# A fused convolution, recurrence and expert kernel: new order of work on four engines, router bias on VectorE, first expert scale on ScalarE, twelve idle products

## The edit

1. All four compute engines get new orders of the same items, in the three parts of the loop. In the middle part TensorE turns the router weights (`weights_turn`) and does the first two expert pairs directly behind `gate_last`, the mix products 0 to 5 stand together, and product 8 stands ahead of `l2_pair(2)`. VectorE takes the router's maximum first and the gatings 0 to 5 in one row.
2. `recurrence_weights` becomes `lag_products` and `input_turns(cc)`. They are called only in iteration 1, so only from the filling order: there the lag products still stand first, and the turns of the input matrices stand behind `gate_last` and `mix_product(0)`. The lag products go to bank B_T.
3. VectorE's tables, one block in iteration 1 and one in iteration 2 before, are separate items: lag and input weights in iteration 1, output weights, rotation table and norm factors in iteration 2. The copies to `ct` stand ahead of the powers.
4. The first batch norm's factor is no longer multiplied into `w_l1` (a product of 128x512 on TensorE, four diagonals and one multiplication on VectorE are gone); ScalarE applies it as the `scale` of the Relu of `hidden`.
5. The router's bias is no longer added by a second TensorE product in each iteration. It is spread to 56 partitions once, and VectorE adds it in an operation of 56x16 in each iteration.
6. Twelve products of 128x64 whose results nobody reads stand ahead of TensorE's first wait for the constants.

```diff
...
@@ -749,7 +753,8 @@
                         after(act, l1_done, dd, 8, k + 1)
                         after(act, l2_done, dd - 1, 8, k + 1)
                         g = bank[g_bank(q, G_TILES.index(("l1", k)))][:, 0:TOK]
-                        nc.scalar.activation(z1[:, k, :], g, ACT.Relu, bias=c1col[:, k // 2:k // 2 + 1])\
+                        nc.scalar.activation(z1[:, k, :], g, ACT.Relu, bias=c1col[:, k // 2:k // 2 + 1],
+                                             scale=acol[:, 0, k // 2:k // 2 + 1])\
                             .then_inc(z1_ready, 1)
 
                 def normalised_again():
...
@@ -904,6 +909,11 @@
             V.tensor_scalar(small[:, 24:25], exps[:, 0:1], -1.0, None, ALU.mult)
             link(V.tensor_scalar(small[:, 25:26], exps[:, 0:1], -float(T), None, ALU.mult))
             exp_of(mags[:], small[:, 24:26], 2)
+            dve.wait_ge(ct_turned, 1)
+            V.tensor_copy(ct[:, 0, :], bank[2][:, 0:C])
+            V.tensor_copy(ct[:, 2, :], bank[2][:, C:2 * C])
+            V.tensor_scalar(ct[:, 1, :], bank[2][:, C:2 * C], -1.0, None, ALU.mult).then_inc(ct_ready, 1)
+            dve.wait_ge(ct_ready, 1)
             dve.wait_ge(ssm_in, 16 * loads["ssm"])
             dve.wait_ge(trig_ready, 1)
 
...
@@ -1000,7 +1005,7 @@
             def lag_weights():
 
                 dve.wait_ge(lag_made, 1)
-                V.tensor_copy(w_lag[:], bank[B_HO][:, 0:T * C].rearrange("p (k c) -> p k c", k=T))
+                V.tensor_copy(w_lag[:], bank[B_T][:, 0:T * C].rearrange("p (k c) -> p k c", k=T)).then_inc(lag_copied, 1)
 
             def chunk_input_weights():
 
@@ -1021,8 +1026,8 @@
                 dve.wait_ge(bnpow_ready, 1)
                 link(V.tensor_tensor(acol[:], acol[:], pcol[:, 6:8], ALU.mult))
                 dve.wait_ge(consts_in, 16 * loads["consts"])
-                for k in range(2 * NQ):
-                    V.tensor_scalar(adiag[:, k, :], ident, acol[:, k // NQ, k % NQ:k % NQ + 1], None, ALU.mult)
+                for k in range(NQ):
+                    V.tensor_scalar(adiag[:, k, :], ident, acol[:, 1, k:k + 1], None, ALU.mult)
 
                 pv = pcol[:, 0:6].rearrange("p (l v) q -> p v l q", v=3)
                 link(V.tensor_tensor(pv[:, 0], pv[:, 0], pv[:, 1], ALU.subtract))
@@ -1045,20 +1050,12 @@
             def expert_factors():
 
                 dve.wait_ge(cst_made, 1)
+                V.tensor_copy(br_all[:].rearrange("p r e -> p (r e)"), bank[B_HO][0:WW, C:C + 2 * NE])
                 for k, hf in enumerate(halves):
                     V.tensor_scalar(w_cst[:, hf], bank[B_HO][0:32, 0:C], pmask[:, k:k + 1], None, ALU.mult)
-                dve.wait_ge(arow_made, 2)
+                dve.wait_ge(arow_made, 1)
                 V.tensor_tensor(w_l2[:].rearrange("p q k -> p (q k)"), w_l2[:].rearrange("p q k -> p (q k)"),
-                                bank[B_FY][:], ALU.mult)
-                V.tensor_tensor(w_l1[:], w_l1[:], bank[B_M][:], ALU.mult).then_inc(factors_made, 1)
-
-            def recurrence_tables():
-
-                chunk_input_weights()
-                output_weights()
-                rotation_table()
-
-            between = {1: recurrence_tables, 2: batch_norm_factors}
+                                bank[B_FY][:], ALU.mult).then_inc(factors_made, 1)
 
             def centre(ln, s):
 
...
@@ -1115,9 +1112,11 @@
                     if valid(dd):
                         lg = bank[B_M][0:WW, 0:16].rearrange("p (r e) -> p r e", r=2)
                         after(dve, rt_done, dd)
-                        V.tensor_reduce(lmax[:], lg, AX_X, ALU.max).then_inc(lmax_ready, 1)
+                        V.tensor_tensor(lgb[:], lg, br_all[:], ALU.add).then_inc(lgb_ready, 1)
+                        after(dve, lgb_ready, dd)
+                        V.tensor_reduce(lmax[:], lgb[:], AX_X, ALU.max).then_inc(lmax_ready, 1)
                         after(dve, lmax_ready, dd)
-                        V.tensor_tensor(lsub[:].rearrange("p (r e) -> p r e", r=2), lg, middle(lmax[:], 2, NE), ALU.subtract)\
+                        V.tensor_tensor(lsub[:].rearrange("p (r e) -> p r e", r=2), lgb[:], middle(lmax[:], 2, NE), ALU.subtract)\
                             .then_inc(lsub_ready, 1)
 
                 def softmax_sum():
...
@@ -1164,9 +1163,25 @@
                         after(dve, ft_done[1], y - 2)
                         V.tensor_tensor(h2[:, r, :], bank[B_FY][:, 0:TOK], h[:, r, :], ALU.add).then_inc(h2_ready, 1)
 
-                def between_weights():
-                    if isinstance(it, int) and it in between:
-                        between[it]()
+                def lag_weights_once():
+                    if isinstance(it, int) and it == 1:
+                        lag_weights()
+
+                def input_weights_once():
+                    if isinstance(it, int) and it == 1:
+                        chunk_input_weights()
+
+                def rotation_table_once():
+                    if isinstance(it, int) and it == 2:
+                        rotation_table()
+
+                def output_weights_once():
+                    if isinstance(it, int) and it == 2:
+                        output_weights()
+
+                def norm_factors_once():
+                    if isinstance(it, int) and it == 2:
+                        batch_norm_factors()
 
                 def carry():
...
@@ -1368,12 +1399,12 @@
             ins.then_inc(ct_turned, 1)
             pe.wait_ge(conv_low, 1)
 
-            def recurrence_weights():
+            def lag_products():
 
                 pe.wait_ge(g_ready, 1)
                 pe.wait_ge(ct_ready, 1)
                 for k in range(T):
-                    o = bank[B_HO][:, C * k:C * k + C]
+                    o = bank[B_T][:, C * k:C * k + C]
                     for cc in range(2):
                         lags = g_in[:, cc, T - 1 - k:T + 1 - k, :].rearrange("p k c -> p (k c)")
                         ins = mm(o, lags, ct[:, cc, :], cc == 0, cc == 1 and k > 1)
@@ -1381,12 +1412,14 @@
                         ins = mm(o, d_raw[:, 1 - k:3 - k, :].rearrange("p a c -> p (a c)"), ident[0:C, 0:C], False, True)
                 ins.then_inc(lag_made, 1)
 
-                for cc in range(2):
-                    for k in range(T // 2):
-                        ins = nc.tensor.transpose(bank[G_TURNED[cc]][:, NS * k:NS * k + NS],
-                                                  g_in[:, cc, 2 * k:2 * k + 2, :].rearrange("p k c -> p (k c)"), ident)
-                    ins.then_inc(win_turned, 1)
-                pe.wait_ge(gate_low, 1)
+            def input_turns(cc):
+
+                if cc == 1:
+                    pe.wait_ge(lag_copied, 1)
+                for k in range(T // 2):
+                    ins = nc.tensor.transpose(bank[G_TURNED[cc]][:, NS * k:NS * k + NS],
+                                              g_in[:, cc, 2 * k:2 * k + 2, :].rearrange("p k c -> p (k c)"), ident)
+                ins.then_inc(win_turned, 1)
 
             def batch_norm_columns():
 
@@ -1401,12 +1434,11 @@
                 after(pe, h_ready, 1)
                 for qq in range(NQ):
                     mm(bank[B_HO][0:32, 0:C], c2m[:, qq, :], w_l3[:, 0, qq, :], qq == 0, False)
-                mm(bank[B_HO][0:32, 0:C], dup8, bo_raw[:], False, True).then_inc(cst_made, 1)
+                mm(bank[B_HO][0:32, 0:C], dup8, bo_raw[:], False, True)
+                mm(bank[B_HO][0:WW, C:C + 2 * NE], ones_row[:, 0:WW], br_row[:].rearrange("p r e -> p (r e)")).then_inc(cst_made, 1)
 
                 after(pe, h1_ready, 2)
-                mm(bank[B_FY][:], onesq[:], adiag[:, NQ:2 * NQ, :]).then_inc(arow_made, 1)
-                after(pe, xn_ready[0], 0)
-                mm(bank[B_M][:], onesq[:], adiag[:, 0:NQ, :]).then_inc(arow_made, 1)
+                mm(bank[B_FY][:], onesq[:], adiag[:, 0:NQ, :]).then_inc(arow_made, 1)
 
             def free_bank(it, q, idx):
 
...
@@ -1432,10 +1464,21 @@
                 c, a, b, y, dd, f = it, it - 1, it - 2, it - 3, it - 4, it - 5
                 r = (q + 1) % 2
 
+                def lag_products_once():
+                    if isinstance(it, int) and it == 1:
+                        lag_products()
+
+                def input_turns_once(cc):
+                    if isinstance(it, int) and it == 1:
+                        input_turns(cc)
+
                 def gate_pair(k):
                     if valid(a):
                         if k == 0:
                             after(pe, h1lo_ready, a)
+                            if isinstance(it, int) and it == 1:
+                                pe.wait_ge(gate_low, 1)
+                                pe.wait_ge(ct_ready, 1)
                         o = free_pair(it, q, k)
                         for n, (w, x) in enumerate(((w_gate_hi, h1_hi), (w_gate_lo, h1_hi), (w_gate_hi, h1_lo))):
                             for par, rows in enumerate(halves):
@@ -1486,9 +1529,7 @@
 
                     if valid(dd):
```

(165 more changed lines are left out.)

233 lines of the change are left out of this document (54 added, 179 removed).

## What the kernel has to compute

```python
t = unfold3x3(x)                                    # [8, 3136, 576]
h1 = relu(t @ W1 + b1)                              # 64 wide
s = sigmoid(h1 @ W2 + b2)                           # 576 wide
h = (t * s) @ W3 + b3                               # 64 wide

u = layernorm(h) @ (B_re + i B_im).T * exp(gamma)   # linear recurrence, 128 complex states
state[l] = A * state[l-1] + u[l]                    # A = exp(-exp(nu) + i exp(theta)); restarted for
h = h + real(state @ C.T) + layernorm(h) @ D.T      # each image, computed in the reference by FFT

xn = layernorm(h)
w = softmax(mean(xn, axis=0) @ Wr + br)             # 8 experts, weights per position
y = relu(bn1(xn @ W1e + b1e)); y = relu(bn2(y @ W2e + b2e)); y = y @ Woe + boe
h = h + sum over experts of w_e * y_e
```

## Baseline

| what | value |
|---|---|
| median of 3 runs | 876.56 us (876.38 to 876.68) |
| profiled execution | 876.82 us, span 874.8 us |
| TensorE busy (PE) | 830.6 us, 95% of the span |
| VectorE busy (DVE) | 699.8 us, 80% |
| ScalarE busy (ACT) | 458.7 us, 52% |
| GpSimd busy (POOL) | 350.8 us, 40% |

### Profiler output for the unedited kernel

One profiled execution on the slowest core, in us unless ns is written; L12 is line 12 of the kernel. 1 busy time (PEld: TensorE's weight loads), 2 busy tenths in 40 slices (PEclk: granted clock), 3 DMA queues, 4 the chain that ended last, 5 costly groups with the idle time before them and its releaser, 6 DMA issues.

```text
span 874.8 us, 20408 instructions
## 1 busy us (share of the span) xinstructions
PE 830.6 (95%) x6593; PEld 489.4 (56%) x6593; DVE 699.8 (80%) x1477; ACT 458.7 (52%) x891; POOL 350.8 (40%) x346
## 2 busy tenths in 40 slices
PE   2778899999999999999999999999999999999986
PEld 1545555665566556655665565555665565655542
DVE  6598887888788878887788778877887787878973
ACT  4344554656465646564555465555555555555433
POOL 4244444334433443344334433443344433433320
PEclk9799999999999999999999999999999999999999
DMA  6312112210221022202220222022201220100000
GB/s 133 79 22 46 30 32 53 54 35 19 52 52 37 15 52 52 44 8 52 52 47 12 46 52 52 11 42 52 52 12 40 52 52 11 45 10 12 12 12 21
DMA packets 131417, 34.21 MB, mean 39 GB/s; under 512 B 124559, under 2 KB 131255, under 8 KB 131383
## 3 DMA queue, kind: packets, MB, share of 16 engines
q1 hardware_dynamic: 129318, 33.18, 17.9%
q10 hardware_dynamic: 2064, 0.60, 0.4%
HBM read 27.33 MB, written 6.42 MB: 39 GB/s over the span
## 4 chain that ended last, share of the span: by engine, by line
PE 86%; DVE 8%; issue 2%; POOL 1%; ACT 1%; ACTq 1%; DMA 0%; DVEq 0%; POOLq 0%
PE bank L1361 78%; PE bank L1473 4%; PE bank L1481 3%; DVE gated L1109 2%; PE bank L1500 1%; PE bank L1532 1%; ACT gate L698 1%; DVE z L1025 0%; DVE w_st L997 0%; POOL rstd L539 0%; DVE z L1206 0%; ACTq L620 0%; DMA w_convC<-in_L_tok_W_dram 0%; DVE hsum L1068 0%; DVE ssum L1077 0%
## 5 line engine op out<-in xcount | busy, mean ns | idle before, releaser
L698 ACT ACTIVATE gate<-bank,b2col 128x448 f32<-128x448 f32 x252 | 146.1, 636 | 149.3 <-PE bank L1361 137.7
L752 ACT ACTIVATE z<-bank,c1col 128x448 f32<-128x448 f32 x224 | 129.2, 638 | 131.5 <-PE bank L1361 131.5
L1361 PE MATMUL bank<-z,w_l 64*64 64x448 f32 (+1 forms) x1344 | 192.2, 552 | 2.2 <-DVE z L1188 1.6
L1188 DVE SCALAR_TENSOR_TENSOR z<-bank,nc2col,wbs 128x448 f32<-128x448 f32 x224 | 140.7, 677 | 43.4 <-PE bank L1361 43.3
L1361 PEld LDWEIGHTS bank<-z,w_l 64*64 64x64 f32 (+1 forms) x1344 | 56.6, 133 | 88.2 <-issue 71.9
L1361 PE MATMUL bank<-xn,w_l 64*64 64x448 f32 x896 | 102.5, 545 | 0.9 <-ACT z L752 0.6
L1109 DVE SCALAR_TENSOR_TENSOR gated<-gate,xa 128x448 f32<-128x448 f32 x162 | 98.5, 631 | 2.8 <-ACT gate L698 2.4
L533 POOL TENSOR_TENSOR rstd<-varr,halfpow 112x8 f32<-112x8 f32 x28 | 47.4, 1694 | 119.2 <-DVE varr L1084 119.2
L1361 PE MATMUL bank<-gated,w_mixA 128*64 128x448 f32 x448 | 95.2, 545 | 0.0
L546 POOL TENSOR_TENSOR h2c<-h,csts 128x448 f32<-128x448 f32 x28 | 32.0, 1142 | 142.4 <-ACT csts L723 142.4
L1361 PE MATMUL bank<-h_hi,w_gate_hi 64*128 64x448 f32 (+1 forms) x252 | 58.6, 418 | 4.8 <-ACT gate L698 4.5
(11 more groups left out here) (225 smaller groups left out, 1613.6 us busy)
## 6 DMA issues: line engine op xcount, KB each, us to landing
out_dram<-ostage SPq DMA_DIRECT2D x56, 112.0 KB
xa<-in_x_dram SPq DMA_DIRECT2D x54, 112.0 KB, 2.9
xc<-in_x_dram SPq DMA_DIRECT2D x52, 112.0 KB, 2.8
xc<-in_x_dram SPq DMA_DIRECT2D x52, 110.0 KB, 2.8
xb<-in_x_dram SPq DMA_DIRECT2D x52, 110.0 KB, 2.8
z<-in_x_dram SPq DMA_DIRECT2D x4, 112.0 KB, 3.1
z<-in_x_dram SPq DMA_DIRECT2D x4, 110.0 KB, 3.2
w2raw<-in_L_tok_W_dram ACTq DMA_DIRECT2D x2, 144.0 KB, 3.1
```

The source lines that it names most:

```text
L698: nc.scalar.activation(gate[:, k % 4, :], g, ACT.Tanh, bias=b2col[:, k:k + 1], scale=0.5)\
L752: nc.scalar.activation(z1[:, k, :], g, ACT.Relu, bias=c1col[:, k // 2:k // 2 + 1])\
L1188: V.scalar_tensor_tensor(z2[:, k, :].rearrange("p (b x) -> p b x", b=NB), g.rearrange("p (b x) -> p b x", b=NB), nc2col[:, k % 2, k // 2:k ...
L1361: return nc.tensor.matmul(dst, lhsT, rhs, start=start, stop=stop, skip_group_check=True)
```

## Timing with the edit

New time over old: 0.998, so close to no change.

The changed kernel takes 875.25 us (median of 12 runs, 873.77 to 876.33) against 876.6 us before (12 runs); the ratio is 0.998, with a 95% interval of 0.9971 to 0.9988. It is 1.4 us faster, where 9.5 us were forecast. The change to the profile is much larger than the change to the time.

A forecast was written before the change was run, and what follows sets the result against it. TensorE was taken to bound the middle, and a chain of waits through VectorE's tables the start. From 876.6 us, 5.6 for the bias product and 3.9 for the start were subtracted, giving 867.1 us; range 859 to 876.

The forecast's parts named there:

- The start: First iterations, until about 90 us: less VectorE work in the chain and fuller TensorE idle time were to give 3.9 us.
- the 2.3 us in the sum: Start: half of the eight diagonals (3.43 us) and the multiplication of w_l (0.60 us) leave the chain of waits.
- spreading the tables over two iterations: Start: VectorE's tables in two iterations should fill another 1 to 2 us of TensorE's idle time.
- The bias product: Each iteration: removing the router's bias product from TensorE saves 0.20 us, 5.6 us over 28; VectorE's addition fits its idle time.
- The wait that the prediction named as its main risk: Router turn behind the last gate waits 0.5 us for wtok in 28 iterations, 14 us, giving 881 us; slower had chance 0.15.
- a new order can only add waits: Middle, 100 to 780 us: TensorE is always busy, so only work taken off it can shorten the kernel.
- The idle products: Before the first wait for constants: twelve products run while TensorE has nothing else to do; no separate gain was given.
- the nothing that was forecast: End of the kernel: the change was taken to give no gain there.

## Afterwards

### Why the prediction was wrong

The prediction was 867 us: 5.6 us less for the router's bias product, 3.9 us less for the start. Measured were 875.25 us against 876.6.

**The start, which made the outcome.** It was forecast to give 3.9 us: less work in VectorE's tables, and tables spread over two iterations that would fill TensorE's idle time. Measured, the loop begins 6.6 us later (159.04 against 152.41 us). This is the main cause: with the orders of the first six iterations put back on all four engines, and all else left changed, the kernel took 867.73 us, 7.5 us less than the changed one. The saving of work was real, but smaller than the 2.3 us in the sum: with the old orders of the start it left the loop beginning 1.8 us earlier than before (150.57 us). The four diagonals that remained took 2.65 us there where eight had taken 3.43, as GpSimd's subtractions ran beside them both times, so half their number was not half their time. The step that failed was the other one, that spreading the tables over two iterations fills idle time and gives 1 to 2 us; the start's new orders were taken to cost nothing. The chain of waits of the kernel before went through VectorE, so VectorE's idle time counts there, and the new orders raised it: from the recurrence's input matrices (`g_in`) to the norm factors it was idle for 17.6 instead of 10.8 us, with 2.0 us less to do. The new stretches are 4.33 us in iteration 1 (its gates come behind the convolution), 3.46 us at the end of iteration 1 (where it had made tables before) and 1.53 us in iteration 2, for a power on GpSimd that took 4.62 us beside VectorE's gatings, while the rotation table's 9.4 us moved ahead of the norm factors. TensorE's wait for the last of these grew from 2.5 to 7.4 us. Behind that hole its granted clock was 0.50 (1.2 GHz) for 6 us: the first products of iteration 3 follow one another at 0.37 us instead of 0.20.

**What the start's loss is made of.** With the output weights and the rotation table alone back in iteration 1 the kernel took 873.21 us (2.0 us less); with one item of GpSimd alone back (its preparation of the mix weights, ahead of the splitting of the next rows), 873.2 us (2.1 us less). The second is a part that the prediction didn't see at all: two of GpSimd's subtractions moved beside VectorE's operations on single columns, and stretched two of them from 0.21 to 1.19 and 1.16 us, which is most of the 2.4 us by which g_in came later. If the two add up, which no run shows, 3.4 us of the 7.5 are left to the other moves in the orders of the four engines and how they play together. One attempt on them, gates 4 to 7 ahead of the convolution with ScalarE's output of the convolution behind tanh 7, took 883.55 us: the wait of 4.33 us fell to 0.41, but iteration 2 began only 1.2 us earlier, and later TensorE waited 5.2 us for that output. How the 3.4 us divide stays open.

**The bias product.** Its price, 0.20 us in each of 28 iterations or 5.6 us, was right: put back into the changed kernel it cost 5.8 us (881.03 us) and 0.21 us in each iteration of the loop. But this holds in the new order only. Moved to VectorE in the old order it gave 1.3 us (875.62): TensorE's turn of the router weights then waited for them (`wtok`) in 10 of the loop's iterations, 2.2 us in all, and the end took 1.0 us longer. The wait that the prediction named as its main risk, for wtok at its new place behind the last gate, did not come: the last part of wtok ended at 422.58 us, the turn was issued at 423.06. It belonged to the order that was given up.

**The new order of the loop.** The prediction held that there a new order can only add waits, so that only work taken off TensorE could shorten the loop. That was wrong too. With the bias product in both, an iteration took 28.91 us in the old order and 28.71 in the new; TensorE had one wait of 0.5 us in the whole loop in the old, none in the new. The loop gained 8.5 us in 20 iterations, where 20 x 0.20 = 4.0 were in the sum. A TensorE that is busy all the time is not at its shortest: the same items follow one another at other distances with other neighbours (0.30 us from the last gate product to the convolution's outer taps, 0.20 to the router's turn). Which of the moves makes the 0.20 us is not shown.

**The idle products and the end.** The twelve idle products ran from 6.83 us in time that was idle. TensorE came to the products of the first convolution at full speed 0.7 us sooner, and waited for g_in all the same (8.9 us). The end gave +0.3 us, as good as the nothing that was forecast. So +6.6 from the start, -8.5 from the loop and +0.3 from the end are the 1.6 us between the two profiled spans. That the kernel with the old orders of the start came out at 867.73 us, beside the 867 predicted, is chance: its start gained 1.8 us and not 3.9, its loop 8.0 and not 4.0.

### What to carry to other kernels

Ask for each stage which engine bounds it, and judge a new order there by that engine's idle time: work that fills a gap of the bounding engine in one iteration and none in the next should stay where it is. The new orders of six iterations at the start lost 7.5 us here, nearly all that 20 iterations of a better loop gained. Where one engine is busy all the time, a removed instruction pays in full only if what comes next is ready earlier by as much; look for the operand with the least slack behind it. And an off-path engine's order belongs in the sum, if its operations come to stand beside small ones of a chain.

### What the runs showed of the hardware

Some operations of GpSimd and VectorE shut each other out. Operations of VectorE with both inputs in SBUF and a single column, 0.21 us alone, took 1.10 to 1.19 us and ended with GpSimd's subtraction; four multiplications of 128x128 by a column took 4.57 us beside four subtractions, 0.86 us otherwise. In the other direction, GpSimd's power of 112x8 once took 4.62 us (1.65 as a rule) beside six gatings of VectorE, and VectorE then stood idle 1.53 us for it. GpSimd's second sum of 128x224 took 3.19 us on the mean of 28 where the first, alike in shape, took 0.67 (before the change they took 0.71 and 0.91); VectorE now runs six gatings in one row beside it. With 28 x 2.5 = 70 us that is more than GpSimd's rise from 350.8 to 410.3 us; TensorE had no wait for it in the loop. The Trainium skill says in "SBUF — State Buffer", section "Who interferes with whom", that a VectorE instruction with two SBUF inputs contends with a GpSimd instruction that reads SBUF, and that the pair is a lock for the whole instruction; the ends that meet within 0.03 us agree with that. The same section says that copies and multiplications by a column can take the pair too when they run in a 2-port mode, which fits the 4.57 us.

The first expert layer's Relu, with a scale from a column beside its bias from a column, took 722 ns against 641 ns with the bias alone, 81 ns more. The Trainium skill gives about 93 ns for each such operand ("ScalarE: Activation LUTs", section "What ACT_TABLE_LOAD costs"); the trace is near that. ScalarE had the time: 54% busy, and no wait of TensorE for it appeared in the loop.
